# One maxima product fewer ahead of the first split, and the copy of the value products moved from ScalarE to VectorE

### Which function is being tuned?

```
x = L0(x, ctx)    # masked self- and cross-attention (a0, a1), feed-forward, layer norms
x = L1(x, ctx)    # causal self- (a2) and cross-attention (a3), each with key lengths
x = L2(x, ctx)    # linear-attention encoder on ctx, decoder on x
x = L3(x, ctx)    # self- and cross-attention (a4, a5), then 8 experts, 2 per token

# each of the six softmax attentions, 16 heads of 8 columns, 256 queries, 256 keys:
score = q @ k.T / sqrt(8)            # masked as the layer says
ctx   = softmax(score) @ v           # per head
```

### What does the change do?

Two things. `FIRST_LEAD` goes from 8 to 7: `in_order` then issues heads 0 to 7 instead of 0 to 8 before the split and turn of group 0, heads 8 and 9 after the first exponential step instead of heads 9 and 10, and two heads instead of one after the second. From the third on the order is as it was. And the copy of the value product to OG becomes VectorE's instead of ScalarE's, in all 24 places, in VectorE's program order at the `v` step. The planner's estimate for that step changes with it, so its order of the two streams may change.

```diff
-FIRST_LEAD = 8
+FIRST_LEAD = 7
 LEAD, EARLY, VALUES_AT, ROWS_AT = 9, 4, 1, 3
...
-    "exps": [("PE", 0.22), ("ACT", 0.48)], "values": [("PE", 1.05), ("ACT", 0.35)],
+    "exps": [("PE", 0.22), ("ACT", 0.48)], "values": [("PE", 1.05), ("DVE", 0.4)],
...
-                def values(st):
-
-                    act.activation(OG[:, st.g, :], wide(st.w)[:, 0:T], ACT.Copy).then_inc(sem["out_copied"], 1)
...
+                def values(st):
+
+                    dve.tensor_copy(OG[:, st.g, :], wide(st.w)[:, 0:T]).then_inc(sem["out_copied"], 1)
```

More of the change, by code:

```diff
@@ L1447, in _ @@
                          "stack": stack, "exps": exps,
-                         "negatives": negatives, "values": values, "out_turn": out_turn, "up": up,
+                         "negatives": negatives, "out_turn": out_turn, "up": up,
                          "lin_k": lin_k, "lin_q": lin_q, "logits": logits, "gates_turn": gates_turn,
@@ L1961, in _ @@
                          "mask_keys": mask_keys, "queries": queries, "keys": keys, "lengths": lengths, "no_keys": no_keys,
-                         "mask_rest": mask_rest, "stack": stack, "maxima": maxima,
+                         "mask_rest": mask_rest, "stack": stack, "maxima": maxima, "values": values,
                          "out_rows": out_rows, "out_product": out_product, "addz": addz, "down": down,
```

### What does the profiler show before the change?

How to read it: one execution, slowest core, us unless ns; L and a number is a source line. 1 busy time by engine, 2 the same in 40 slices (tenths; PEclk the granted TensorE clock), 3 DMA queues, 4 the chain that set the end, 5 groups by cost and what they waited for, 6 DMA issues and landing times. The chain is left out here.

```text
span 321.3 us, 5135 instructions; the slowest of 8 cores (313.6 to 321.3 us)
## 1 busy us (share of the span) xinstructions
PE 255.9 (80%) x1773; PEld 156.1 (49%) x1773; DVE 161.4 (50%) x571; ACT 134.7 (42%) x280; POOL 45.2 (14%) x112
## 2 busy tenths in 40 slices
PE   4669977798987898668978567968798589869996
PEld 2325544354554674334435334535453245347885
DVE  7697336962425945778363443444932393232111
ACT  5425733375335273314823112115382258254442
POOL 7201102110330110101034000120100110000000
PEclk9999999799997999987999987995999899999999
DMA  6398001400001400040000010001400100000000
GB/s 141 62 348 257 2 2 47 135 3 1 23 3 42 141 3 0 21 137 0 4 0 0 2 26 0 1 2 41 139 3 0 27 0 3 0 1 2 0 0 18
DMA packets 10209, 13.15 MB, mean 41 GB/s; under 512 B 1104, under 2 KB 7368, under 8 KB 10056
## 3 DMA queue, kind: packets, MB, share of 16 engines
q1 hardware_dynamic: 10184, 12.82, 13.7%
HBM read 10.27 MB, written 0.13 MB: 32 GB/s over the span
## 5 line engine op out<-in xcount | busy, mean ns | idle before, releaser
L1382 ACT ACTIVATE P<-ST 128x512 f32<-128x512 f32 (+1 forms) x96 | 52.3, 579 | 15.1 <-PE ST L1105 11.3
L924 PE MATMUL SA<-max_pick,identb 128*128 128x512 bf16 x154 | 40.2, 391 | 0.0
L1821 DVE TENSOR_REDUCE NEG<-SA 128x2 f32<-128x512 f32 x48 | 30.2, 684 | 10.7 <-PE SA L1059 10.7
L1059 PE MATMUL SA<-PK,PQ 128*128 128x256 bf16 (+1 forms) x96 | 19.8, 310 | 11.8 <-DVE NEG L1821 4.6
L1142 PE MATMUL W<-P,V 128*32 128x256 f32 (+1 forms) x384 | 24.9, 376 | 3.2 <-ACT P L1382 3.1
L1817 DVE CUSTOM_DVE_ANT_0 HB<-SA,mask_q 128x256 f32<-128x256 f32 x64 | 23.1, 420 | 4.8 <-PE SA L1059 4.2
L1505 POOL TENSOR_TENSOR RS<-MV,minus_half 128x2 f32<-128x2 f32 x15 | 10.6, 708 | 104.2 <-DVE MV L1653 104.2
L1829 DVE RECIPROCAL RC<-W 128x8 f32<-128x8 f32 x24 | 5.0, 208 | 39.9 <-PE W L1125 39.9
L1362 ACT ACTIVATE PQ<-W,ones_row 64x512 bf16<-64x512 f32 x24 | 16.4, 682 | 19.0 <-PE W L1004 18.8
L1388 ACT ACTIVATE MT<-W 128x256 bf16<-128x256 bf16 x24 | 8.7, 383 | 32.5 <-PE W L1116 32.4
L1264 PE MATMUL ST<-XT,EXPERT 128*128 128x256 f32 x64 | 19.5, 392 | 2.8 <-ACT HB L1443 2.0
(11 more groups left out here) (248 smaller groups left out, 437.3 us busy)
## 6 DMA issues: line engine op xcount, KB each, us to landing
EXPERT<-in_expert_mats SPq DMA_DIRECT2D x8, 512.0 KB, 5.2
ROW<-in_rows SPq DMA_DIRECT2D x1, 1796.0 KB
SQ<-Q SPq DMA_DIRECT2D x36, 32.0 KB
MAT<-in_mats SPq DMA_DIRECT2D x2, 512.0 KB, 5.4
MAT<-in_mats SPq DMA_DIRECT2D x1, 768.0 KB, 8.6
MAT<-in_mats SPq DMA_DIRECT2D x1, 704.0 KB, 5.5
SK<-K SPq DMA_DIRECT2D x18, 32.0 KB
MAT<-in_mats SPq DMA_DIRECT2D x1, 516.0 KB, 10.2
```

The lines of the kernel that those rows point to most:

```text
L924: pe.matmul(SA[0][:, :], identb[:, :], max_pick[:, :, :].rearrange("p j c -> p (j c)"), start=True, stop=True)
L1059: last = pe.matmul(bank[:, at:at + n_keys], query[:, qt * 128:(qt + 1) * 128], key[:, 0:n_keys], start=True, stop=st.mask != "causal", ski ...
L1382: act.activation(P[:, *probs(st.g, st.k, 0, used)], ST[n % EXP_BANKS][:, 0:used], ACT.Exp, scale=ATTN_SCALE).then_inc(sem["prob"], 1)
L1821: ins = dve.tensor_reduce(dst, tile, AX.X, ALU.max)
```

### What were the times without the change?

| | |
|---|---|
| time, median of 3 runs | 323.21 us (322.67 to 325.04) |
| profiled execution, its time | 323.11 us |
| its span, slowest core (all cores) | 321.3 us (313.6 to 321.3) |
| TensorE matmul busy | 255.9 us, 80% |
| VectorE busy | 161.4 us, 50% |
| ScalarE busy | 134.7 us, 42% |
| GpSimd busy | 45.2 us, 14% |
| the OG copies (line 1392, ScalarE) | 24, each 0.383 us |
| a masked maximum on VectorE (line 1817, 128x256 f32 out of PSUM) | 64, mean 0.420 us |
| an unmasked maximum on VectorE (line 1821, 128x512 f32) | 48, mean 0.684 us |

### Faster or slower?

Slower: a run takes 0.96% more time than it did.

The kernel after takes 326.1 us (median of 20 runs, 324.3 to 328.8), the kernel before 323.19 us (20 runs): a ratio of 1.0096, 95% interval 1.0074 to 1.0118, so about 3.1 us slower by that ratio. The profiled spans of the eight cores go from 313.6 to 321.3 us before to 318.3 to 323.3 us after.

The account below looks back on a forecast made before the run. It took VectorE's chain of maxima to bound the late attentions, and VectorE's waits for TensorE to matter in the masked ones. Terms -1.0 + 0.9 - 0.6 gave about -0.7 us: 322.5 us, range 320.0 to 325.5.

Parts of the forecast that it names:

- the lead of one head fewer: Masked attentions a0, a1, perhaps a2: about 0.4 us each survives, about -1.0 us; lost again in a3, a4, a5.
- the copies on VectorE: Six attentions: the 0.42 us copy ahead of the last head's maximum delays the next turn about 0.15 us each, +0.9.
- the relief of ScalarE: ScalarE gains 0.38 us per group, but is not the limit where exponentials wait for TensorE: 0.1 us per attention, -0.6.
- The wait of VectorE that the prediction read there: Masked attentions: VectorE waits 0.51 us for TensorE at 64.05, TensorE having waited 0.39 us for head 8's bank.
- the reasoning: Late attentions: first turn and four exponentials some 0.5 us sooner, lost from group 2's turn on to VectorE's maxima.
- The copy's price: Value product's copy: 0.38 us on ScalarE, put at 0.42 on VectorE, like a masked maximum of that shape.
- The delay that was expected in all six attentions: Last head's maximum starts at the copy's end, 267.84 instead of 267.72, delaying the turn: about +0.15 us per attention.
- The strongest rival: Masked attentions: copies queue behind VectorE's backlog, turns stall TensorE, two or three lose 1 us each: about 325.5 us; no separate chance.

### Why was the prediction wrong?

It forecast 322.5 us, about 0.7 us faster, as a sum of three terms: -1.0 us for the lead of one head fewer, +0.9 us for the copies on VectorE, -0.6 us for the relief of ScalarE. Measured were 326.1 us, about 3.1 us slower.

**The main cause had no term.** The prediction took the order of the two streams as given, without a reason. The change also edits the planner's estimate of the value step, and with the new estimate the planner moved steps of the side stream, the one with the work on the context. At the start of the fourth attention (a3) the side stream's query projection came to stand between a3's own projection and the side stream's key-value product. One semaphore counts the features of keys and queries together, and the product waits for all counts that its stream has ahead of it in the plan. So it waited for the query feature, which it does not read. TensorE stood 2.60 us, a3's query selection came 2.6 us later (8.31 us after the statistics of the layer norm ahead of a3, before 5.73), and the stretch from that norm to the one behind a3 went from 38.3 to 40.7 us. With the estimate alone changed, copy and lead as before, the kernel took 1.27% longer than before (327.37 us). With only those two neighbours, projection and product, swapped in the changed kernel it took 321.68 us, 0.76% less than before. So the place of these two steps is worth more than the whole loss. The new order with a product that waits for the keys' count alone was not run.

**Why it is worth more than 2.6 us.** Compared at about the same granted clock (0.86 to 0.88), a3's first maximum came some 1.6 us later than before (12.6 to 12.8 us after the statistics ahead of a3, then 14.2 to 14.5), because part of the wait was made up in the steps between. The rest is put down to the clock and was not taken apart: behind the wait it was 0.59 over 4.2 us on the core looked at, and all eight cores had a lowered clock up to a3's first maximum, four of eight before, none with the neighbours swapped. The Trainium skill, "TensorE: Matmul & The Clock Gate", section "HAM oscillation — how this bites in real kernels", describes a kernel in which waits for transfers between bursts of products put TensorE back to half rate each time. This trace shows the like behind a wait for VectorE, with 0.59, and 1.00 at that place with the two neighbours swapped. But a lowered clock there also occurs without this wait: 0.50 over 3.0 us on the same core of the kernel before, and 0.74 up to the first maximum on five of eight cores with the context keys turned earlier. So with the wait it is on every core, and the wait is not its only source; how much of the loss it brings by the clock is not shown. The linear-attention stage behind a3 also took longer where a core's clock was low (16.1 us at full clock, 17.6 to 19.1 at 0.81 to 0.90); which cores dip there was not controlled, and that share is not separated.

**The first lead was mis-sized and misplaced.** The prediction gave it -1.0 us, kept in the masked attentions, where VectorE was to wait for TensorE, and lost in the others. Alone it gave 0.76% (2.5 us). In the masked cross-attention a1 nothing stayed (35.0 us between the layer norms around it, as before). The wait of VectorE that the prediction read there, 0.51 us, stands on a core whose granted clock was 0.66 at that time; on a core at full clock VectorE was busy without a gap, 4.00 of 4.00 us. So a1 goes as the last attention does: with the lead alone its first exponential came 0.77 us sooner after the first split, and VectorE's first wait behind it came 7.28 us after that split in both. In a2, a3, a4 and a5 0.14, 0.25, 0.18 and 0.12 us stayed. In a5, the last attention, the reasoning held: in the changed kernel the first exponential came 3.94 us after the start of the unbroken maxima, before 4.62, and of these 0.68 us group 2's turn kept 0.07. These stretches explain 0.7 us; the other 1.8 us were not found in any step. In the profiles they go with fewer stretches of low clock (at a3's start one core of eight, before four; a1 at 36.4 us on no core, before on two). This stays open.

**The copy's price was right, its place was not.** 0.42 us were put down and 0.424 measured. The delay that was expected in all six attentions, 0.15 us each, is 0.02 us in a5 (4.11 to 4.13 us between two turns), where the maximum behind the copy started 0.34 us after the copy's start and not behind its end. It is large in one place: in a1, with the old order, the copy waited 0.91 us at the head of VectorE's queue, the side stream's statistics ran behind it instead of in that gap, and the last head's maximum came 0.67 us later. The Trainium skill, "Perfetto Trace Analysis", section "Tensor Engine Instruction (MATMUL, LD_WEIGHTS)", calls the queues of VectorE and ScalarE strict FIFO; these rows agree, the statistics starting at 68.47 us behind a copy that started at 68.13. The net of copy and relief was put at +0.3 us and is about +1.2 us, by the difference of two runs (with copy and lead in the old order 0.9962 of before, with the lead alone 0.9924); 0.7 us of it is a1's, the rest was not found in a step, and the relief of ScalarE was not measured apart. In the kernel after, that layer norm's statistics had left a1 and the 0.7 us is not there.

**The other side.** The strongest rival, 325.5 us by copies queuing behind maxima in the masked attentions, came near in time by luck and was another mechanism: a1 took 35.1 us after the change and 35.0 before.

### What carries over to other kernels?

Where a planner or scheduler orders the program by estimates, an edit of an estimate is an edit of the program: compare the two orders first, and undo the estimate alone before anything is said of the code. A semaphore that counts two kinds of result, waited for up to all that its stream has issued, makes a reader wait for what it does not read; here that cost nothing in one order and 2.60 us in another, so look for such a reader. Before a short wait is read as an engine's limit, look at the granted clock of that core and at a core at full clock. And judge an operation moved to another engine's queue by what will stand behind it while it waits, not by its own duration.

### What did the runs show of the hardware?

A wait of 2.60 us on TensorE was followed by 4.2 us at a mean granted clock of 0.59, in which the six selecting products (line 1004) took 1.49 us instead of 0.82; the kernel before had 3.0 us at 0.50 at that place without such a wait. The same copy of 128x256 f32 out of PSUM took 0.383 us on ScalarE and 0.424 on VectorE, where the next operation started 0.34 us after the copy's start.
